# Batch 0 of a graph-layer kernel: nine block additions on GpSimd, six rows of column sums on TensorE, four gate banks

### Which function is being tuned?

```python
def layer0(x, W, U, w_scale):             # W = adj: [8, 2048, 2048] float32
    Ws = 0.5 * (W + swapaxes(W, -1, -2))
    A = sigmoid(U @ U.T)
    K = Ws * A[None, :, :]
    d = rsqrt(maximum(K.sum(axis=-1), 1e-12))
    K = K * d[:, :, None] * d[:, None, :]
    return w_scale * einsum('bnm,bmc->bnc', K, x)
def layer1(x, adj, weight, bias):
    return einsum('bmn,bmo->bno', adj, x @ weight) + bias
x = layernorm(x + layer0(x, adj, U, w_scale))
x = layernorm(x + layer1(x, adj, weight, bias))
```

### Which lines change?

In batch 0 alone, the second chunk of each group of three from chunk 14 on (nine chunks: five of four blocks, two of three, one of two and one of one) takes another way: ScalarE copies its turned blocks from PSUM into an SBUF slot of `kt_more`, and GpSimd adds them to the row from there. VectorE still multiplies all chunks. GpSimd adds only the rows 1 to 8 into `shared`; the rows 9 to 14 go through matmuls with the matrix of ones, of which those of rows 9 to 13 stand among the chunks, and those of row 14, of `shared` and of row 15 at the end. These sums build up in a bank of `ps_o` instead of `ps_c`, and the gates rotate through four banks instead of three.

```diff
--- before.py
+++ after.py
@@ -43,6 +43,8 @@
 FIRST = 4
 CLEAR_AT = 1
 KT = 6
+ON_POOL = (14, 17, 20, 23, 26, 29, 32, 35, 38)
+HEAD_ONES_FROM = 9
 Z_ORDER = (2, 0, 3, 1)
 
 
@@ -157,6 +159,17 @@
     ONES_FROM = T - BY_ONES
     spans = [(j, lo, min(lo + SPAN, j)) for j in range(1, ONES_FROM) for lo in range(0, j, SPAN)]
     SUMMED = len(spans)
+    head_spans = [span for span in spans if span[0] < HEAD_ONES_FROM]
+    SLOTS = KT - 2
+
+    def summed_by(b):
+
+        return len(head_spans) + SUMMED * b
+
+    def added(b, c):
+
+        return NCH * b + c + 1 - sum(1 for k in ON_POOL if b or k <= c)
+
     first_of_row = {}
     for c, (j, _, _) in enumerate(chunks):
         first_of_row.setdefault(j, c)
@@ -251,6 +264,8 @@
         sum_done = sem("sum_done")
         acc_step = sem("acc_step")
         sums_zero = sem("sums_zero")
+        flip_out = sem("flip_out")
+        pool_sum = sem("pool_sum")
         k_done = sem("k_done")
         col_ready = sem("col_ready")
         col_out = sem("col_out")
@@ -302,6 +317,10 @@
             lane = P * sum(len(chunks[k][2]) for k in ahead(c)) if since(b, c) < 0 else 0
             return banks[bank(b, c)][:, lane:lane + w]
 
+        def gated(b, c):
+
+            return gate_banks[c % 4][:, 0:P * len(chunks[c][2])] if b == 0 else banked(gate_banks, b, c)
+
         def bank(b, c):
             return since(b, c) % 3 if since(b, c) >= 0 else 3
 
@@ -399,9 +418,33 @@
             pool.affine_select(out=ident[:, :], in_=ident[:, :], compare_op=ALU.not_equal, fill=1.0, base=0,
                                pattern=[[-1, P]], channel_multiplier=1).then_inc(ident_1, 1)
 
+            def add(c):
+                j, g, blocks = chunks[c]
+                w = P * len(blocks)
+                n = ON_POOL.index(c)
+                k = rows[:, place(j, 0), g * CW:g * CW + w]
+                pool.wait_ge(flip_out, n + 1)
+                pool.tensor_tensor(k, k, kt_more[:, n % SLOTS, 0:w], ALU.add).then_inc(pool_sum, 1)
+
+            def head_sums():
+
+                pool.wait_ge(sums_zero, 1)
+                n = 0
+                for j in range(T + 1):
+                    for c in ON_POOL:
+                        if chunks[c][0] == j:
+                            add(c)
+                    for _, lo, hi in [span for span in head_spans if span[0] == j - 1]:
+                        pool.wait_ge(k_done, first_of_row[j - 1] + (hi - 1) // CHUNK + 1)
+                        if n:
+                            pool.wait_ge(acc_step, n)
+                        acc = shared[:, lo * P:hi * P]
+                        pool.tensor_tensor(acc, acc, rows[:, place(j - 1, 0), lo * P:hi * P], ALU.add).then_inc(acc_step, 1)
+                        n += 1
+
             def column_sums(b, par):
 
-                base = SUMMED * b
+                base = summed_by(b - 1)
                 pool.wait_ge(sums_zero, b + 1)
                 for n, (j, lo, hi) in enumerate(spans):
                     pool.wait_ge(k_done, NCH * b + first_of_row[j] + (hi - 1) // CHUNK + 1)
@@ -410,7 +453,7 @@
                     acc = shared[:, lo * P:hi * P]
                     pool.tensor_tensor(acc, acc, rows[:, place(j, par), lo * P:hi * P], ALU.add).then_inc(acc_step, 1)
 
-            column_sums(0, 0)
+            head_sums()
             column_sums(1, 1)
             for t in range(B // 2 - 1):
                 column_sums(2 * t + 2, 0)
@@ -425,11 +468,13 @@
                 into = banked(turn_banks, b, c)
                 if first_of_row[j] == c:
                     pe.wait_ge(adj_in[place(j, par)], loads(j, b, t, 1))
-                if since(b, c) >= 3:
-                    pe.wait_ge(sum_done, NCH * b + c - 2)
+                if b == 0 and c - 3 in ON_POOL:
+                    pe.wait_ge(flip_out, ON_POOL.index(c - 3) + 1)
+                elif since(b, c) >= 3:
+                    pe.wait_ge(sum_done, added(b, c - 3))
                 elif since(b, c) < 0 and c > 0:
                     if not ahead(c):
-                        pe.wait_ge(sum_done, NCH * b + c)
+                        pe.wait_ge(sum_done, added(b, c - 1))
                 elif since(b, c) < 0 and b > 1:
                     pe.wait_ge(n1_read, 2 * (b - 1))
                 for k, i in enumerate(blocks):
@@ -441,7 +486,10 @@
 
                 j, g, blocks = chunks[c]
                 w = P * len(blocks)
-                if since(b, c) >= 3:
+                if b == 0:
+                    if c >= 4:
+                        pe.wait_ge(k_done, c - 3)
+                elif since(b, c) >= 3:
                     pe.wait_ge(k_done, NCH * b + c - 2)
                 elif since(b, c) < 0:
                     if c > 0 and not ahead(c):
@@ -451,25 +499,29 @@
                         pe.wait_ge(y_out, PHASES * b)
                     else:
                         pe.wait_ge(n0_step, N0_STEPS * (PHASES * b - 1) + Y_READ)
-                pe.matmul(banked(gate_banks, b, c), u_left[:, j * P:(j + 1) * P], u_right[:, g * CW:g * CW + w],
+                pe.matmul(gated(b, c), u_left[:, j * P:(j + 1) * P], u_right[:, g * CW:g * CW + w],
                           start=True, stop=True).then_inc(gate_ready, 1)
 
-            def column_sums(b, par, j):
-
-                if j == ONES_FROM:
-                    pe.wait_ge(acc_step, SUMMED * (b + 1))
-                    pe.wait_ge(sum_done, NCH * (b + 1))
-                    for g in range(G):
-                        pe.matmul(ps_c[32 * g:32 * g + 32, :], ones[:, :], shared[:, g * CW:(g + 1) * CW],
-                                  start=True, stop=False, skip_group_check=True)
-                for g in range(G):
+            def column_sums(b, par, j, into, started):
+
+                for g in range((j - 1) // CHUNK + 1):
                     w = min(CW, (j - CHUNK * g) * P)
                     pe.wait_ge(k_done, NCH * b + first_of_row[j] + g + 1)
-                    last = pe.matmul(ps_c[32 * g:32 * g + 32, 0:w], ones[:, :],
+                    last = pe.matmul(into[32 * g:32 * g + 32, 0:w], ones[:, :],
                                      rows[:, place(j, par), g * CW:g * CW + w],
-                                     start=False, stop=(j == T - 1), skip_group_check=True)
+                                     start=(g not in started), stop=(j == T - 1), skip_group_check=True)
+                    started.add(g)
                 if j == T - 1:
                     last.then_inc(col_ready, 1)
+
+            def column_sums_before(b, into, started):
+
+                pe.wait_ge(acc_step, summed_by(b))
+                pe.wait_ge(sum_done, added(b, NCH - 1))
+                for g in range(G):
+                    pe.matmul(into[32 * g:32 * g + 32, :], ones[:, :], shared[:, g * CW:(g + 1) * CW],
+                              start=(g not in started), stop=False, skip_group_check=True)
+                    started.add(g)
 
             def turn_sums(b):
                 pe.wait_ge(col_out, b + 1)
@@ -596,8 +648,13 @@
 
             def close_build(b, par):
 
+                started = head_started if b == 0 else set()
+                into = ps_c if b else ps_o[:, 0, :]
+                if b == 0:
+                    column_sums(b, par, T - 2, into, started)
+                column_sums_before(b, into, started)
                 for j in range(ONES_FROM, T):
-                    column_sums(b, par, j)
+                    column_sums(b, par, j, into, started)
                 turn_k(b, par, 0)
                 turn_k(b, par, 1)
                 turn_sums(b)
@@ -616,11 +673,15 @@
                 last.then_inc(u_turned, 1)
             pe.wait_ge(u_ready, 2)
             pe.wait_ge(ident_1, 1)
+            head_started = set()
             for c in range(0, NCH, 2):
                 for k in (c, c + 1):
                     build_chunk(0, 0, 0, k)
                 for k in (c, c + 1):
                     gate_chunk(0, k)
+                for j in range(HEAD_ONES_FROM, T - 2):
+                    if c <= first_of_row[j + 1] + 4 < c + 2:
+                        column_sums(0, 0, j, ps_o[:, 0, :], head_started)
             close_build(0, 0)
             for b in range(B - 1):
                 mix_batch(b, b % 2, b > 0)
@@ -676,11 +737,11 @@
         def _(act):
             def gate(b, c):
                 act.wait_ge(gate_ready, NCH * b + together(b, c) + 1)
-                act.activation(banked(gate_banks, b, c), banked(gate_banks, b, c), ACT.Sigmoid).then_inc(gate_done, 1)
+                act.activation(gated(b, c), gated(b, c), ACT.Sigmoid).then_inc(gate_done, 1)
 
             def degrees(b):
                 act.wait_ge(col_ready, b + 1)
-                act.copy(sums[:, :], ps_c[:, :]).then_inc(col_out, 1)
+                act.copy(sums[:, :], ps_c[:, :] if b else ps_o[:, 0, :]).then_inc(col_out, 1)
 
             def spread_out(b):
                 act.wait_ge(row_used, T * b + T)
@@ -724,8 +785,18 @@
             def clear_sums():
```

(19 more changed lines are left out.)

### What did one profiled run look like?

One profiled execution on the slowest core, in us unless ns is written; L12 is line 12 of the kernel. 1 busy time (PEld: TensorE's weight loads), 2 busy tenths in 40 slices (PEclk: granted clock), 3 DMA queues, 4 the chain that ended last, 5 costly groups with the idle time before them and its releaser, 6 DMA issues.

```text
span 866.4 us, 13545 instructions
## 1 busy us (share of the span) xinstructions
PE 828.6 (96%) x4864; PEld 421.4 (49%) x4864; DVE 573.2 (66%) x1557; ACT 314.6 (36%) x663; POOL 259.4 (30%) x166
## 2 busy tenths in 40 slices
PE   4779999999999999999999999999999999999996
PEld 3445445554455544555345544555445554455533
DVE  4981479655796368962788547965589636896146
ACT  4454323432343414444235332343234341444300
POOL 1660037300581006800176003730058100680000
PEclk9999999999999999999999999999999999999999
DMA  8990998659967598577976589865987759850761
GB/s 335 421 345 1 328 356 292 236 168 367 340 220 290 176 373 302 171 291 250 390 269 204 224 313 367 289 220 179 363 336 240 291 184 371 297 170 1 264 246 25
DMA packets 79842, 227.57 MB, mean 263 GB/s; under 512 B 38688, under 2 KB 38816, under 8 KB 63392
## 3 DMA queue, kind: packets, MB, share of 16 engines
q1 hardware_dynamic: 79328, 226.65, 71.7%
q10 hardware_dynamic: 448, 0.07, 0.0%
HBM read 222.50 MB, written 4.19 MB: 262 GB/s over the span
## 4 chain that ended last, share of the span: by engine, by line
PE 80%; DMA 10%; DVE 6%; issue 2%; SPq 1%; POOL 1%; ACT 0%; POOLq 0%; DVEq 0%
PE ps_a L512 21%; PE ps_o L565 21%; DMA rows<-in_adj 10%; PE ps_t L494 9%; PE ps_t L436 7%; PE ps_c L494 4%; PE ps_c L436 4%; PE ps_a L454 3%; PE ps_o L636 2%; PE ps_v L454 2%; PE ps_o L576 2%; DVE rows L791 1%; PE ps_c L463 1%; PE ps_v L551 1%; PE ps_o L436 1%
## 5 line engine op out<-in xcount | busy, mean ns | idle before, releaser
L411 POOL TENSOR_TENSOR shared<-shared,rows 128x1024 f32<-128x1024 f32 (+7 forms) x160 | 258.7, 1617 | 517.4 <-ACT shared L725 444.7
L565 PE MATMUL ps_o<-rows,xs 128*64 128x512 f32 x896 | 213.9, 603 | 1.3 <-DVE xs L858 0.9
L679 ACT ACTIVATE ps_a<-ps_a 128x512 f32<-128x512 f32 (+3 forms) x195 | 93.8, 519 | 255.1 <-PE ps_a L454 255.1
L512 PE MATMUL ps_a<-rows,shared 128*64 128x512 f32 x640 | 176.4, 600 | 0.0
L783 DVE TENSOR_TENSOR rows<-rows,ps_t 128x512 f32<-128x512 f32 (+3 forms) x195 | 111.8, 608 | 25.8 <-PE ps_t L436 25.8
L791 DVE SCALAR_TENSOR_TENSOR rows<-rows,ps_a 128x512 f32<-128x512 f32 (+3 forms) x195 | 112.0, 606 | 1.8 <-ACT ps_a L679 0.5
L436 PEld LDWEIGHTS ps_t<-ident,rows 128*128 128x128 f32 x669 | 73.4, 143 | 80.9 <-issue 55.7
L565 PEld LDWEIGHTS ps_o<-rows,xs 128*64 128x64 f32 x896 | 56.2, 136 | 110.3 <-issue 110.3
L436 PE MATMUL ps_t<-ident,rows 128*128 128x128 f32 x669 | 98.8, 286 | 7.2 <-DMA rows<-in_adj 2.8
L512 PEld LDWEIGHTS ps_a<-rows,shared 128*64 128x64 f32 x640 | 50.1, 136 | 92.0 <-issue 85.3
L703 ACT COPY shared<-ps_t 128x512 f32<-128x512 f32 x64 | 34.5, 595 | 146.8 <-PE ps_t L494 146.8
(11 more groups left out here) (118 smaller groups left out, 799.1 us busy)
## 6 DMA issues: line engine op xcount, KB each, us to landing
rows<-in_adj SPq DMA_DIRECT2D x128, 1024.0 KB, 6.9
rows<-in_adj SPq DMA_DIRECT2D x128, 512.0 KB, 8.1
rows<-in_adj SPq DMA_DIRECT2D x64, 256.0 KB, 9.0
xs<-in_x SPq DMA_DIRECT2D x8, 512.0 KB, 6.9
out<-xs SPq DMA_DIRECT2D x7, 512.0 KB, 3.8
out<-xs SPq DMA_DIRECT2D x2, 128.0 KB, 2.1
out<-xs SPq DMA_DIRECT2D x4, 64.0 KB, 1.7
rows<-in_L_gnn_U SPq DMA_DIRECT2D x1, 128.0 KB, 2.1
```

The lines of the kernel that those rows point to most:

```text
L411: pool.tensor_tensor(acc, acc, rows[:, place(j, par), lo * P:hi * P], ALU.add).then_inc(acc_step, 1)
L512: product = pe.matmul(ps_a[C * half:C * half + C, phase, :], z[:, i], moving, start=first, stop=True, skip_group_check=True)
L565: last = pe.matmul(ps_o[C * q:C * q + C, h, :], xs[:, par, m, :], rows[:, place(m, par), g * CW:(g + 1) * CW], start=(m == spread_order[0] ...
L679: act.activation(banked(gate_banks, b, c), banked(gate_banks, b, c), ACT.Sigmoid).then_inc(gate_done, 1)
```

### How fast was the old version?

| what | before |
|---|---|
| time, median of 3 runs | 871.54 us (871.18 to 872.22) |
| the profiled execution's own time | 868.17 us |
| its span | 866.4 us |
| busy: PE / DVE / ACT / POOL | 828.6 / 573.2 / 314.6 / 259.4 us |
| granted TensorE clock | 0.998 |
| L411, GpSimd's additions into `shared`, x160 | mean 1617 ns |
| L783, addition of 128x512 from a PSUM bank | mean 608 ns |
| L679, sigmoid of 128x512 | mean 519 ns |
| L703, ScalarE's copy of 128x512 from PSUM to SBUF | mean 595 ns |

### What did the forecast say?

VectorE was taken to bound batch 0's build and TensorE what follows, which shifts as a whole. From 871.5 us, less 4.3 for additions, plus 0.2 for stalls, came 867.4; predicted 867.5 us, range 866.5 to 869.8.

### Did it help?

The kernel needs nearly the same time, 0.41% less.

The changed kernel takes 866.82 us (median of 18 executions), against 871.27 us for the kernel before, timed in turn with it. The ratio is 0.9959, interval 0.9939 to 0.9979: 3.6 us faster, between 1.8 and 5.3. (The bare medians lie 4.5 us apart.

The account below looks back on a forecast made before the run.

Parts of the forecast that it names:

- VectorE bounds batch 0's build from about 28 us on: Batch 0's build: rows of the matrix bind only until about 28.2 us, then VectorE never rests (10.00 of 10 us).
- The nine additions are 4.3 us of VectorE: Batch 0's build: 29 blocks of additions leave VectorE, at 0.59 us per four blocks, 4.3 us; nothing is added to it.
- GpSimd loses more than it gains: GpSimd in batch 0: it loses twelve sums of wide rows, more than the additions it takes over.
- TensorE, busy 7 in 10, stays just under VectorE; short stalls cost a few tenths: Batch 0's build: about 5 us of ones matmuls fit into TensorE's 26 us stretch; 0.2 us in the sum.
- a milder form of the stalls: Batch 0's build: half of the gain lost to TensorE stalls, 869.5 us; called likelier than the 873 us case, no separate chance.
- Copy and GpSimd addition have over 1 us to spare: Before batch 0's multiplications: ScalarE copy about 0.6 us, GpSimd addition of 512 columns about 0.9, over 1 us to spare.
- The rows should not stop it: Batch 0's loading: at 417 GB/s the last row of the matrix is in SBUF before 47 us.
- The tail behind the last multiplication keeps its length: End of batch 0's build: the stretch after VectorE's last multiplication, from which the degrees follow, stays as long as before.
- What follows shifts as a whole: Behind batch 0's build: the rest starts from its end, is bound by TensorE and should shift as a whole.

### Why the prediction came out right in its number and wrong in some of its steps

The forecast was 867.5 us, and 866.82 us was measured. The change took nine additions from VectorE in batch 0 and gave them to GpSimd, and gave TensorE six rows of column sums (the ones matmuls) and a fourth bank for the gates. The steps do not all hold, and the agreement is in part luck: the stalls were put 2.4 to 2.9 us too low, and a gain of about 2 us that the sum did not contain made up for it.

- "VectorE bounds batch 0's build from about 28 us on": held. With the ones matmuls and the fourth gate bank alone, and all additions on VectorE, the build's last multiplication ended at 60.85 us as before and the time ratio was 0.9998 (0.9966 to 1.0031).
- "The nine additions are 4.3 us of VectorE": held. They are 4.45 us.
- "GpSimd loses more than it gains" (twelve sums of wide rows against nine additions): held, and it is needed. With the additions moved but all column sums left on GpSimd, the kernel took 0.84% longer than before; GpSimd ended at 67.4 us instead of 59.3.
- "TensorE, busy 7 in 10, stays just under VectorE; short stalls cost a few tenths": this step failed. The sum had 0.2 us for it. VectorE's new idle time was 3.1 and 2.6 us in two profiles, so the build ended only 1.36 and 1.82 us earlier. The five sets of ones matmuls were priced well (0.98 us each, against 1.06), but they were weighed as an average against a gap of 3 in 10. TensorE takes its work in the order of the program: each set stands in one piece ahead of turned blocks that VectorE or the GpSimd route needs next, and TensorE rose from 6.7 us of 10 to 9.4. With the five sets left out the build ended at 57.18 us, 3.7 us earlier than before. The prediction also named a milder form of the stalls, in which half of the gain is lost to them (869.5 us). That is what the build did, and somewhat worse: of 4.45 us, 1.36 and 1.82 us were left. The Trainium skill ("TensorEngine Tiling (Array Packing)", Key Properties) says that tiles of the array run matmuls in parallel and independently. The trace agrees: a set over three column groups (row 9, 1152 columns in all) holds TensorE for 0.98 us, one over four groups (row 13, 1664 columns) for 0.99 us.
- "Copy and GpSimd addition have over 1 us to spare": failed in part. The addition of 512 columns takes 1.28 us; the 0.9 us came from halving a piece of 1.83 us of the chain of waits, which shows only the part of an instruction that lies on the chain. The trace of the kernel before had GpSimd's column sums at 2.37 us for 1024 columns and 1.28 us for 512. Two multiplications waited 0.56 and 0.31 us for GpSimd. With this route taken out (VectorE adding one column of each of the nine chunks) and the ones matmuls kept, 1.95 us of idle time were left of 2.6 to 3.1, so the route's own share is 0.7 to 1.1 us. The Trainium skill ("GPSIMD Engine Reference", section 3.1) has a float32 addition of 2048 columns at 4.5 us; an estimate by columns from that page is 1.12 us for 512, nearer to this trace than the halved piece.
- The fourth gate bank had no term in the sum. With three banks, as before, the build of the changed kernel ended at 62.44 us, 1.6 us later than before, and no gain was certain (ratio 0.9987, interval 0.9963 to 1.0011). A gate that waited up to 1.27 us for its bank blocked the turned blocks behind it.
- "The rows should not stop it": held but for 0.28 us in one profile, behind a wait of TensorE for a row.
- "The tail behind the last multiplication keeps its length": held. From the first reduction of the degrees to their next instruction it is 2.42 us in both (60.88 to 63.30, 59.53 to 61.95), and the first product behind the build starts 1.35 us earlier (66.42 and 65.07 us).
- "What follows shifts as a whole": the number rests on this step, and the times do not bear it out. The build ended 1.4 to 1.8 us earlier, while the time fell by 3.6 us (1.8 to 5.3) and, in a second comparison, by 3.3 us (1.2 to 5.5). These two intervals alone would still allow for the step. But with VectorE held up by two extra instructions, so that the build ended 0.4 us later than before, 2.4 us of gain remained (0.7 to 4.3), and with three gate banks, where it ended 1.6 us later, the time was at most 1.0 us higher. The kernel before timed against itself gave 0.9992 (0.9963 to 1.0022), no clear gain of its own.

The main cause of the gain is that VectorE, the bound of batch 0's build, has nine additions fewer: with these put back and all the rest of the change kept, the gain is gone (ratio 0.9998, 0.9966 to 1.0031). The additions held VectorE for 4.45 us. The ones matmuls in TensorE's order took back about 2 us of it and GpSimd's route 0.7 to 1.1 us, so the build ended 1.4 to 1.8 us earlier, and even that only with the fourth gate bank.

About 2 us of the measured 3.6 are not explained. They must arise behind batch 0, where both kernels do the same work, since the first product behind the build starts only as much earlier as the build ends. They go with VectorE's missing additions and need neither GpSimd's route (with the nine additions cut to one column the time fell by 5.1 us) nor an earlier end. They show in the long executions: over all comparisons the kernel before took more than 872 us in 39 of 106 executions and the ones matmuls with the fourth bank alone in 4 of 10, but the changed kernel and the four variants of it that were at least as fast as the kernel before (VectorE held up, three gate banks, no ones matmuls among the chunks, additions cut to one column) in 2 of 72. (The variant with all column sums left on GpSimd, 0.84% longer than before, is not counted.) An earlier end alone does not do that: with 1.8 us taken off each, 21 of the 106 would still be above 872 us.

The candidate is TensorE's waits for rows that are loaded again for the next batch. The two batches in which such a wait lasted over 2 us, with a lower clock behind it, made up 8.0 of the 8.8 us between a long and a short execution of the kernel before. But the profiles at hand do not favour the changed kernel: behind batch 0 the sum of these waits was 4.7 and 10.3 us in two profiles of the kernel before and 8.6 and 8.4 us in two of the changed one. Why a lighter VectorE in batch 0 should make long executions rarer was not shown.

### What carries over to other kernels?

Before filling an engine that is "7 in 10 busy" and takes its work in program order, ask what each inserted piece will stand in front of, and how far ahead that engine runs; here 5 us of work, put into 30 us in which TensorE had 9 us to spare, cost VectorE about 2 us. When work is moved off a bottleneck, the buffers of the engine that becomes the next one matter as much as the move: one more bank decided whether the build ended earlier or later than before. A number that comes out right is no proof of its terms: compare the end of the changed stretch itself, which repeated to 0.5 us where whole executions spread over 8, and do not take for granted that the whole time follows it.

### What did the runs show of the hardware?

TensorE's granted clock fell behind single short waits. In the first profile of the changed kernel TensorE waited 2.19 us for a row of the next batch (its timeline, then the busy times):

```profile
448.62 0.66 PE L481 MATMUL ps_c<-ident,rows 128*128 128x128 f32 x4 [2.19 <-DMA rows<-in_adj]
```

```profile
440.00:450.00 10.00, 7.81 (x43) 3.71 (x43) 6.86 (x19) 2.64 (x7) 5.24 (x4) 0.96 0.75 269
450.00:460.00 10.00, 10.00 (x49) 4.32 (x49) 7.50 (x21) 3.97 (x9) 6.36 (x4) 0.87 0.56 188
```

From 450 to 452 us the granted clock was 0.50, the 1.2 GHz level, and eight matmuls took 3.03 us there that took 1.94 us at 455 us. That batch took 107.0 us from one end of a build to the next, against 103.1 us in the profile of before, where no such wait fell: the wait and the slow stretch together cost 4 us, as much as the change was to bring. The clock also fell to 0.50 behind waits of 2.79 and 2.11 us in the kernel before and of 1.97 us with VectorE held up, but stayed at 1.00 behind one of 1.99 us in the second profile of the changed kernel, so the length of the wait alone does not decide it.

GpSimd's float32 addition from SBUF to SBUF took 1.28 us for 512 columns. VectorE's instructions of that size took 0.68 or 0.69 us with and without it, and followed each other at 0.60 us in both kernels.
